# Rows B and C of a selective scan brought to all partitions through DRAM, with products moved between engines and memories

**Profile.** One profiled execution on the slowest core, in us unless ns is written; L12 is line 12 of the kernel. 1 busy time (PEld: TensorE's weight loads), 2 busy tenths in 40 slices (PEclk: granted clock), 3 DMA queues, 4 the chain that ended last, 5 costly groups with the idle time before them and its releaser, 6 DMA issues.

```text
span 1339.6 us, 19635 instructions
## 1 busy us (share of the span) xinstructions
PE 1198.9 (89%) x6865; PEld 947.1 (71%) x6865; DVE 1060.5 (79%) x1653; ACT 783.2 (58%) x2300; POOL 491.6 (37%) x269
## 2 busy tenths in 40 slices
PE   5999899976859998899979999999989998979797
PEld 4676566754748876678867788778778776857575
DVE  2343899989999999899999989999988998882301
ACT  0535864856486568566857586566775656632411
POOL 1110263354434345335345425334355432631200
PEclk6899899978989999999999999999989999989999
DMA  9413412141201230313112211340031304242221
GB/s 213 135 33 85 124 49 76 48 121 35 62 1 36 93 95 1 87 64 111 46 45 92 88 40 51 103 156 32 2 110 64 95 13 129 64 110 95 71 95 40
DMA packets 87088, 100.75 MB, mean 75 GB/s; under 512 B 32205, under 2 KB 73396, under 8 KB 86991
## 3 DMA queue, kind: packets, MB, share of 16 engines
q1 hardware_dynamic: 86990, 99.50, 25.1%
HBM read 88.49 MB, written 10.98 MB: 74 GB/s over the span
## 4 chain that ended last, share of the span: by engine, by line
PE 58%; DVE 25%; issue 10%; ACT 3%; DMA 2%; SPq 2%; POOL 0%; DVEq 0%; POOLq 0%; ACTq 0%
PE ps L1603 9%; PE ps L1614 5%; DVE hs L1146 5%; PE ps L1452 4%; PE ps L1369 4%; DVE hs L1138 3%; DVE hs L1153 3%; PE ps L1616 2%; PE ps L1396 2%; PE ps L1340 2%; PE ps L1470 2%; DVE Rs L934 2%; PE ps L1536 2%; PE ps L1378 2%; PE ps L1509 2%
## 5 line engine op out<-in xcount | busy, mean ns | idle before, releaser
L610 POOL TENSOR_TENSOR acc<-acc,hs 128x1024 f32<-128x1024 f32 x128 | 304.8, 2381 | 492.6 <-DVE hs L1146 477.2
L1146 DVE TENSOR_TENSOR_SCAN hs<-dA,hs 128x1024 f32<-128x1024 f32 x128 | 301.8, 2358 | 3.4 <-ACT dA L821 3.2
L821 ACT ACTIVATE dA<-dt,Aneg 128x255 f32<-128x255 f32 x512 | 215.3, 502 | 38.2 <-DVE hs L1146 34.7
L1603 PE MATMUL ps<-x5T,FW 128*128 128x256 f32 x768 | 197.0, 390 | 5.5 <-DMA FW<-in_fw 4.5
L1603 PEld LDWEIGHTS ps<-x5T,FW 128*128 128x128 f32 x768 | 135.4, 195 | 42.6 <-issue 7.5
L1138 DVE TENSOR_TENSOR hs<-dtx,ps 128x1024 f32<-128x1024 f32 x128 | 153.4, 1198 | 10.0 <-PE ps L1500 9.6
L1153 DVE TENSOR_TENSOR hs<-hs,ps 128x1024 f32<-128x1024 f32 x128 | 155.5, 1215 | 2.1
L1614 PE MATMUL ps<-hid,FW 128*128 128x256 f32 x512 | 116.5, 380 | 2.2 <-issue 2.2
L555 POOL TENSOR_TENSOR rstd<-var,half 128x2 f32<-128x2 f32 (+1 forms) x48 | 36.8, 766 | 197.9 <-DVE var L930 196.8
L884 ACT ACTIVATE hid<-ps 128x512 f32<-128x512 f32 x96 | 56.0, 597 | 89.3 <-PE ps L1604 89.2
L1614 PEld LDWEIGHTS ps<-hid,FW 128*128 128x128 f32 x512 | 95.7, 190 | 17.0 <-issue 4.7
(11 more groups left out here) (236 smaller groups left out, 2375.0 us busy)
## 6 DMA issues: line engine op xcount, KB each, us to landing
FW<-in_fw SPq DMA_DIRECT2D x48, 1024.0 KB, 5.4
FW<-in_w SPq DMA_DIRECT2D x16, 1024.0 KB, 5.3
Kc<-k_all SPq DMA_DIRECT2D x7, 480.0 KB, 6.3
V<-v_all SPq DMA_DIRECT2D x7, 480.0 KB, 7.6
out_dram<-Rs SPq DMA_DIRECT2D x8, 256.0 KB, 2.2
Wq<-in_wq SPq DMA_DIRECT2D x1, 1024.0 KB, 7.0
Wo<-in_wo SPq DMA_DIRECT2D x1, 1024.0 KB, 25.4
Kbd<-k_all SPq DMA_DIRECT2D x64, 15.0 KB, 1.8
```

Source lines behind the costliest of these rows:

```text
L610: nc.gpsimd.tensor_tensor(acc[:], acc[:], hs[:, (NS * b + n) % 3], ALU.add).then_inc(added, 1)
L821: last = nc.scalar.activation(dA[:, n % 2, m, 1:T], d[:, m, 1:T], ACT.Exp, scale=Aneg[:, m, n:n + 1])
L1146: vec.tensor_tensor_scan(h1, dA[:, n % 2].rearrange("p m t -> p (m t)"), h1, 0.0, ALU.mult, ALU.add)\
L1603: mm(h, FW1[:, k, m * P:(m + 1) * P], x5T[:, k], start=k == 0, stop=False)
```

**Starting point.**

| | before |
|---|---|
| time, median of 3 | 1341.06 us (1339.34 to 1343.47) |
| profiled execution | 1341.39 us, span 1339.6 us |
| TensorE busy (matmuls) | 1198.9 us, 89% |
| VectorE busy | 1060.5 us, 79% |
| ScalarE busy | 783.2 us, 58% |
| GpSimd busy | 491.6 us, 37% |
| chain that ended last | TensorE 58%, VectorE 25%, issue 10%, ScalarE 3% |
| granted TensorE clock, 40 slices | 6 to 9 tenths of full speed, mean 0.944 |
| DMA | 100.75 MB, 25.1% of 16 engines' span |

**Reference program.**

```python
def step(h, inp):
    xt, dt, bt, ct = inp
    A_bar = jnp.exp(dt[..., None] * A)
    h = A_bar * h + (dt * xt)[..., None] * bt[:, None, :]
    y = jnp.einsum('ben,bn->be', h, ct)
    return (h, y)
```

**Patch.** B and C are no longer split and no longer go through TensorE. ScalarE copies the 32 rows out of PSUM, one DMA stores them in DRAM, and for each step one DMA reads row B and one reads row C from DRAM into all 128 partitions of SBUF (128 KB each; two buffers for B, three for C). The input product goes to PSUM (`u_ps`, two banks), and the scan reads it there; the other fills have six banks in place of eight. Of 16 output products, those of states 1, 3, 6, 8, 11 and 13 are made by GpSimd, ahead of its addition. GpSimd's addition no longer waits for the next scan. To find room in SBUF, the three transposed copies of the rows, x1T, xrT and x4T, share one tile, with waits that keep them apart. All interleaving lists and the bank list are new (left out here, as are the declarations of semaphores and the removed `pe_S`).

```diff
+GPSIMD_OUT = (1, 3, 6, 8, 11, 13)
...
     "D": [("z0",), ("z1",)],
-    "S": [(f"bc{n}",) for n in range(NS)],
+    "S": [],
     "E": [("my",)],
...
     k2_all = nc.dram_tensor("k2_all", (NB, D, KEYS), fp32).ap()
+    bc_all = nc.dram_tensor("bc_all", (NB, 2 * NS, T), fp32).ap()
     b_all = nc.dram_tensor("b_all", (3, 28, P), bf16).ap()
...
-        ps = ctx.enter_context(nc.psum_tensor("ps", [P, 8, 512], fp32))
-        x1T = sb("x1T", [P, ND, T]); x2T = sb("x2T", [P, ND, T]); xrT = sb("xrT", [P, ND, T])
+        ps = ctx.enter_context(nc.psum_tensor("ps", [P, 6, 512], fp32))
+        u_ps = ctx.enter_context(nc.psum_tensor("u_ps", [P, NM, T], fp32))
+        x1T = sb("x1T", [P, ND, T]); x2T = sb("x2T", [P, ND, T]); xrT = x4T = x1T
         xr = x2T
...
         hid = sb("hid", [P, MF, T])
-        bc3 = [sb(f"bc3_{h}", [96, T], bf16) for h in range(2)]
+        Bs = sb("Bs", [P, 2, T]); Cs = sb("Cs", [P, 3, T])
         small = sb("small", [P, T])
...
             Ct = sb("Ct", [CH, 2, NB * KEYS], stack=st)
-        x4T = sb("x4T", [P, ND, T]); q2T = sb("q2T", [P, ND, T]); Kbd2 = sb("Kbd2", [P, ND, 4, KEYS])
+        q2T = sb("q2T", [P, ND, T]); Kbd2 = sb("Kbd2", [P, ND, 4, KEYS])
         o2T = q2T
...
             return free[k], turn + 2
+        def out_of(k):
+            b, n = divmod(k, NS)
+            early = [i for i in GPSIMD_OUT if i <= n]
+            if n in GPSIMD_OUT:
+                return weighted, len(GPSIMD_OUT) * b + len(early)
+            return outs, (NS - len(GPSIMD_OUT)) * b + n + 1 - len(early)
...
                 sp.wait_ge(split_stored, 16)
+                sp.wait_ge(padded, 1)
                 sp.dma_start(bo3[0:3].rearrange("s n f -> s (n f)"), b_all[:, 24:28].rearrange("s r f -> s (r f)")).then_inc(bo_loaded, 16)
...
+            def sp_S(b):
+                sp.wait_ge(bc_ready, b + 1)
+                sp.dma_start(bc_all[b], bcr).then_inc(bc_stored, 16)
+                yield "store"
+                sp.wait_ge(bc_stored, 16 * (b + 1))
+                for n in range(NS):
+                    k = NS * b + n
+                    if k >= 2:
+                        sp.wait_ge(u_ready, k - 1)
+                    sp.dma_start(Bs[:, k % 2], bc_all[b, n:n + 1].broadcast_to([P, T])).then_inc(b_loaded[k % 2], 16)
+                    yield f"B{n}"
+                    if k >= 3:
+                        sp.wait_ge(*out_of(k - 3))
+                    sp.dma_start(Cs[:, k % 3], bc_all[b, NS + n:NS + n + 1].broadcast_to([P, T])).then_inc(c_loaded[k % 3], 16)
+                    yield f"C{n}"
             def load_net(n, w1_, w2_):
...
             def pool_Z():
-                nc.gpsimd.memset(V2[:], 0.0).then_inc(v2_zeroed, 1)
-                po.wait_ge(v2_zeroed, 1)
-                yield "start"
                 po.wait_ge(*emptied("Z", 0, "ki"))
...
                 nc.gpsimd.memset(Kbd2[:], 0.0).then_inc(k2_zeroed, 1)
+                nc.gpsimd.memset(V2[:], 0.0).then_inc(v2_zeroed, 1)
                 po.wait_ge(slot_stored[0], stored_by(STAGED, 0))
...
                         po.wait_ge(acc_ready, b + 1)
-                    po.wait_ge(*emptied("S", b, f"bc{n}"))
+                    k = NS * b + n
+                    h = hs[:, k % 3]
+                    if n in GPSIMD_OUT:
+                        po.wait_ge(scan_done, k + 1)
+                        po.wait_ge(c_loaded[k % 3], 16 * (k // 3 + 1))
+                        nc.gpsimd.tensor_tensor(h, h, Cs[:, k % 3:k % 3 + 1].broadcast_to([P, NM, T]), ALU.mult).then_inc(weighted, 1)
+                        yield f"out{n}"
+                    po.wait_ge(*out_of(k))
                     if n:
                         po.wait_ge(added, NS * b + n)
-                    if n + 1 < NS:
-                        po.wait_ge(scan_done, NS * b + n + 2)
-                    nc.gpsimd.tensor_tensor(acc[:], acc[:], hs[:, (NS * b + n) % 3], ALU.add).then_inc(added, 1)
+                    nc.gpsimd.tensor_tensor(acc[:], acc[:], h, ALU.add).then_inc(added, 1)
                     yield f"add{n}"
...
                 act.wait_ge(*filled("A", b, "x1T"))
+                if b == 2:
+                    act.wait_ge(*filled("N", 0, "skip1"))
+                elif b > 2:
+                    act.wait_ge(*filled("X", b - 3, "q2"))
                 copy(x1T[:].rearrange("p k t -> p (k t)"), bank("A", b, "x1T")).then_inc(free_of("A", b, "x1T"), 1)
...
                 act.wait_ge(*filled("N", b, "xrT"))
+                act.wait_ge(*(filled("A", b + 1, "q3") if b + 1 < NB else filled("X", b - 2, "q2")))
                 copy(xrT[:].rearrange("p k t -> p (k t)"), bank("N", b, "xrT")).then_inc(free_of("N", b, "xrT"), 1)
...
                 act.wait_ge(*filled("N", b, "dbc"))
-                copy(bc3[b % 2][0:32], bank("N", b, "dbc")[64:96, 0:T]).then_inc(bc_hi, 1)
-                copy(dbc, bank("N", b, "dbc")[0:DTR, 0:T]).then_inc(dbc_ready, 1)
+                if b:
+                    act.wait_ge(bc_stored, 16 * b)
+                copy(bcr, bank("N", b, "dbc")[64:96, 0:T]).then_inc(bc_ready, 1)
+                copy(dbc, bank("N", b, "dbc")[0:DTR, 0:T]).then_inc(free_of("N", b, "dbc"), 1)
                 yield "dbc"
...
                 act.wait_ge(*filled("X", b, "x4T"))
+                if b + 1 < NB:
+                    act.wait_ge(*filled("N", b + 1, "skip1"))
                 copy(x4T[:].rearrange("p k t -> p (k t)"), bank("X", b, "x4T")).then_inc(free_of("X", b, "x4T"), 1)
...
                     yield f"taps{g}"
-                dve.wait_ge(bc_hi, b + 1)
-                vec.tensor_tensor(bcr, bank("N", b, "dbc")[64:96, 0:T], bc3[b % 2][0:32], ALU.subtract).then_inc(dve_link["N"], 1)
-                links["N"] += 1
-                dve.wait_ge(dve_link["N"], links["N"])
-                dve.wait_ge(dbc_ready, b + 1)
-                link(vec.tensor_copy(bc3[b % 2][32:64], bcr))
-                dve.sem_inc(free_of("N", b, "dbc"), 1)
-                vec.tensor_tensor(bc3[b % 2][64:96], bcr, bc3[b % 2][32:64], ALU.subtract).then_inc(bc3_ready, 1)
-                yield "bc3"
...
             def dve_S(b):
-                link = tools("S")
-                def bc(n):
-                    return bank("S", b, f"bc{n}").rearrange("p (s t) -> p s t", s=2)
                 def states_input(n):
                     k = NS * b + n
-                    dve.wait_ge(*filled("S", b, f"bc{n}"))
+                    dve.wait_ge(b_loaded[k % 2], 16 * (k // 2 + 1))
                     if n == 0:
                         dve.wait_ge(dt_ready, 2 * b + 2)
-                    if k >= 3:
-                        dve.wait_ge(added, k - 2)
-                    link(vec.tensor_tensor(hs[:, k % 3], dtx[:], bc(n)[:, 0:1, :].broadcast_to([P, NM, T]), ALU.mult))
+                    if k:
+                        dve.wait_ge(scan_done, k)
+                    vec.tensor_tensor(u_ps[:], dtx[:], Bs[:, k % 2:k % 2 + 1].broadcast_to([P, NM, T]), ALU.mult).then_inc(u_ready, 1)
+                    dve.wait_ge(u_ready, k + 1)
...
                 for n in range(NS):
-                    h = hs[:, (NS * b + n) % 3]
-                    h1 = h.rearrange("p m t -> p (m t)")
-                    dve.wait_ge(dA_ready, NS * b + n + 1)
-                    vec.tensor_tensor_scan(h1, dA[:, n % 2].rearrange("p m t -> p (m t)"), h1, 0.0, ALU.mult, ALU.add)\
+                    k = NS * b + n
+                    h = hs[:, k % 3]
+                    dve.wait_ge(dA_ready, k + 1)
+                    if k >= 3:
+                        dve.wait_ge(added, k - 2)
+                    vec.tensor_tensor_scan(h.rearrange("p m t -> p (m t)"), dA[:, n % 2].rearrange("p m t -> p (m t)"),
+                                           u_ps[:].rearrange("p m t -> p (m t)"), 0.0, ALU.mult, ALU.add)\
                         .then_inc(scan_done, 1)
...
                         yield f"in{n + 1}"
-                    dve.wait_ge(scan_done, NS * b + n + 1)
-                    vec.tensor_tensor(h, h, bc(n)[:, 1:2, :].broadcast_to([P, NM, T]), ALU.mult)\
-                        .then_inc(free_of("S", b, f"bc{n}"), 1)
-                    yield f"out{n}"
+                    if n not in GPSIMD_OUT:
+                        dve.wait_ge(scan_done, k + 1)
+                        dve.wait_ge(c_loaded[k % 3], 16 * (k // 3 + 1))
+                        vec.tensor_tensor(h, h, Cs[:, k % 3:k % 3 + 1].broadcast_to([P, NM, T]), ALU.mult).then_inc(outs, 1)
+                        yield f"out{n}"
...
             def pe_D(b):
-                pe.wait_ge(dbc_ready, b + 1)
+                pe.wait_ge(*emptied("N", b, "dbc"))
                 for g in range(2):
```

(74 more changed lines are left out.)

69 lines of the change are left out of this document (15 added, 54 removed).

**Effect.** Run time went up by 5.3%.

The change made the kernel slower: 1411.23 us (median of 4 runs, 1410.56 to 1413.98) against 1340.2 us (4 runs) in the same session, a ratio of 1.053 with a 95% interval of 1.0509 to 1.0551. The profiled execution has a span of 1409.7 us, 70.1 more than before.

A forecast was written before the change was run, and what follows sets the result against it. TensorE and VectorE were taken to limit the kernel together from 120 to 1240 us. VectorE's sum near zero, TensorE's minus 70 worth perhaps half, less a little for banks and shared rows, gave 1315 us, range 1270 to 1365.

The forecast's parts named there:

- TensorE's relief: TensorE between 120 and 1240 us: minus 70 us of small matmuls, worth perhaps half in time.
- VectorE's load: VectorE's change in work between 120 and 1240 us: savings and hold-ups were to sum to near zero.
- an operation with two SBUF operands nearly stands still while GpSimd works: VectorE beside GpSimd: such operations stand nearly still; 128 input and 80 output products now read SBUF twice.
- The price for the products: VectorE's next input products meeting GpSimd's 48 output products: 1 to 2 us each, 50 to 95 us.
- VectorE's sum: VectorE's work: minus 83, plus 70 to 115 us, near zero.
- minus 83: VectorE's savings in us: 48 output products 58, split of B and C some 15, scan at most 10.
- plus 70 to 115: VectorE's added us: 50 to 95 from GpSimd's output products, some 20 from the softmax products on GpSimd.
- handing six output products to GpSimd saves 58 us of VectorE: VectorE loses 48 output products of 1.215 us, 58 us; GpSimd takes them at 114 us and has room.
- TensorE loses 70 us of work: TensorE loses 256 small matmuls, about 35 us for each of two lines of 128: 70 of 1199 us.
- six banks and the shared rows would take a little back: Six banks in place of eight and shared transposed rows: a little of the gain lost, no size given.
- the row loads would land in time: Loads of 128 KB, once per step of some 8 us: should land in time, at times behind 1 MB weight loads.
- The strongest way to the other side: Nearly every input and output product meets GpSimd, VectorE gains 60 us or more, about 1375 us; chance of slower 0.32.

**Why the prediction was wrong.**

The prediction was 1315 us, with 1365 as the upper end; the kernel took 1411.2, against 1340.2 before.

The main cause of the measured outcome is that VectorE and GpSimd stand still for each other, now that VectorE's products read two operands in SBUF. In two runs GpSimd's scan work was cut to 8 of 256 tokens (called short work from here on). That brought the changed kernel from 1411.2 to 1349.9 us, and the kernel before from about 1341 to 1318.0: 61 us against 22.5, so 39 of the 70 us lie in what GpSimd's full work costs. That the second SBUF operand makes the difference was shown by two more runs. With VectorE's products reading PSUM beside the same GpSimd work, no input product took over 1.23 us (up to 3.44 with rows in SBUF), and the time fell to 1386.7. With the old interleaving lists (the old order of each engine's queue) and the rows in SBUF, the full additions cost 149 us (1329.7 to 1478.8). The Trainium skill, page "SBUF — State Buffer", says in the section "Who interferes with whom" that a VectorE instruction with two SBUF inputs contends with a GpSimd instruction that reads SBUF, and in the section "SBUF: two separate sides" that whichever of the two starts first gets the ports for its whole instruction while the other blocks. This case's trace agrees: an input product handed over at 452.00 us, 0.03 us after a product of GpSimd, ended 1.1 us after it, and GpSimd's next addition took 3.23 us in place of 2.38 behind it.

The step that failed is the one from busy time to time: TensorE's relief was entered as a gain of 35 us and VectorE's load as no loss. The runs showed no gain from TensorE's relief (12 us more), a loss of 39 us from GpSimd's full work, and 20 us more with the new lists, for which the sum had no term.

Point by point:

- That an operation with two SBUF operands nearly stands still while GpSimd works: right. The price for the products was given as 50 to 95 us; input products took 69 us more, and the 80 output products 10 us more than at 1.215 us each. Of GpSimd's 48 output products 24 held up an input product, by 2 us each.
- That VectorE's sum would stay near zero: its terms, minus 83 and plus 70 to 115, give minus 13 to plus 32 us, and the upper part was dropped. Busy time rose by 29.0 us. The saving was there (49 us of output products, 10 of scans, 17 of the split). Beside the 69 us of the input products, everything else rose by 35.5 us, where 20 were allowed, and operations over a few elements were not thought of. The router's mask took 12.5 us in place of 7.0, its cast of indices 8.7 in place of 4.5. With the products freed by reading PSUM these two stayed at 12.5 and 8.7 us, and with short GpSimd work they were 7.0 and 4.5. With the old lists and full additions they were 7.0 and 4.5 as well: it is the new lists that put them beside GpSimd's work.
- That handing six output products to GpSimd saves 58 us of VectorE: wrong in effect. With them back on VectorE the kernel took 1406.2 us in place of 1411.2: input products fell from 222.6 to 167.6 us, which pays for nearly all of the 64 us that VectorE took on.
- That TensorE loses 70 us of work and that this would be worth half: both parts failed. The 70 us are 256 matmuls times 0.27 to 0.29 us each, but the records of matmuls overlap. In the kernel before one row matmul follows the other after 0.11 us:

```profile
761.74 0.27 PE L1499 MATMUL ps<-bc,Sel 96*128 96x256 bf16 x1
761.85 0.27 PE L1500 MATMUL ps<-bc,Sel 96*128 96x256 bf16 x1
761.96 0.27 PE L1499 MATMUL ps<-bc,Sel 96*128 96x256 bf16 x1
762.07 0.27 PE L1500 MATMUL ps<-bc,Sel 96*128 96x256 bf16 x1
762.18 3.62 PE L1452 MATMUL ps<-FW,hid 128*128 128x256 f32 x16
```

At 0.11 us each the 256 are worth 28 us. With rows by DMA alone, the old lists and short additions, TensorE was 26 us less busy, VectorE 26 us more, and the kernel took 1329.7 us, 12 more than with rows by TensorE. The two engines were read as joint limits; here the relief of the one became idle time, while the other gained work. Whether VectorE's added work is all of the 12 us was not tested apart from the row loads.

- That six banks and the shared rows would take a little back, and the lists nothing: the sum had no term for the lists. With short GpSimd work, own tiles for the rows changed 1349.9 to 1350.2 us (5 us less by the ratios to the kernel before) and eight banks to 1350.7. The old lists with the same rows by DMA, own tiles and eight banks took 1329.7 us, with more work on VectorE. So by elimination 20 of the 70 us came with the new lists, or with what else sets these two runs apart: the six output products on GpSimd and an addition that no longer waits for the next scan. Which of the lists' entries are at fault was not tried. What shows is a first input product at 150 us (137 with the old lists and rows by DMA) and, in the changed kernel with short work, VectorE busy 398 of 480 us in mid-kernel.
- That the row loads would land in time: right. They took 3.9 and 4.6 us (medians), and VectorE waited 11.8 us for them.
- The strongest way to the other side, that nearly every product meets GpSimd, VectorE gains 60 us or more and the kernel ends at about 1375 us: right in its direction, not in its condition or its size. 39 of 128 input products and 5 of 80 output products took over 1.3 us and VectorE gained 29 us, yet the time went 36 us beyond 1375.

The account, with short GpSimd work as the base: 1318.0 for the kernel before, 12 us for rows by DMA, 20 us for the new lists with what else is in the change, 61 us for GpSimd's full work, 1411. The kernel before has 22.5 us of the last kind. Of the 61 us, some 24.5 are the hold-ups of VectorE's products; the rest was not divided between its small operations and the length of GpSimd's own work.
